# A six-stage transformer kernel: routing groups with a buffer place for every row, and expert rows gathered a chunk further ahead

**Profile.** The page is one execution under the profiler, slowest core; times in us unless marked ns, Lnnn a source line. Parts: engine busy times, 40 slices in busy tenths (PEclk is TensorE's granted clock), DMA queues, the critical chain, the costliest instruction groups (busy, mean ns, idle before and its releaser), DMA issues. The chain is left out here.

```text
span 1969.3 us, 23575 instructions
## 1 busy us (share of the span) xinstructions
PE 1255.7 (64%) x6114; PEld 935.0 (47%) x6177; DVE 1272.5 (65%) x4065; ACT 716.0 (36%) x1402; POOL 843.1 (43%) x843
## 2 busy tenths in 40 slices
PE   2209949999999939938777788930001000699998
PEld 2208827766676638826555564520001000477766
DVE  3315545677776634546777756659999988466765
ACT  1016723444444416725444454510000000255554
POOL 2465572122221134546565542016655565155554
PEclk9999968999898969979999998955555555699999
DMA  9013310000000003310000000940001001000000
GB/s 315 34 59 89 92 48 11 12 21 20 17 21 12 11 30 89 96 43 14 14 14 14 11 1 22 183 73 0 1 1 44 1 1 32 11 6 8 9 11 11
DMA packets 85250, 73.98 MB, mean 38 GB/s; under 512 B 18111, under 2 KB 78915, under 8 KB 83588
## 3 DMA queue, kind: packets, MB, share of 16 engines
q1 hardware_dynamic: 76932, 55.80, 11.2%
q0 software_dynamic: 8192, 16.79, 2.9%
HBM read 37.43 MB, written 35.13 MB: 37 GB/s over the span
## 5 line engine op out<-in xcount | busy, mean ns | idle before, releaser
L352 POOL TENSOR_TENSOR s_h_low<-s_hf,s_h_high 128x512 fp32r<-128x512 f32 (+1 forms) x288 | 352.2, 1229 | 377.5 <-ACT s_h_high L348 376.9
L1848 POOL DMA_INDIRECT slots_in<-s_queries,s_to_slot x128 | 127.6, 997 | 394.0 <-DVE s_to_slot L1798 358.4
L348 ACT CAST s_h_high<-s_hf 128x512 fp32r<-128x512 f32 (+1 forms) x288 | 170.4, 592 | 61.1 <-DVE s_hf L493 41.2
L561 ACT ACTIVATE s_ga<-bank 128x512 f32<-128x512 f32 x192 | 114.9, 599 | 172.5 <-PE bank L618 172.1
L1009 ACT ACTIVATE s_scratch<-bank,s_negm 128x128 f32<-128x128 f32 (+1 forms) x320 | 108.3, 409 | 161.6 <-DVE s_negm L1095 161.0
L616 PE MATMUL bank<-s_x_high,s_m_high 128*128 128x512 f32 x384 | 162.5, 423 | 0.0
L617 PE MATMUL bank<-s_x_low,s_m_high 128*128 128x512 f32 x384 | 156.4, 407 | 0.0
L618 PE MATMUL bank<-s_x_high,s_m_low 128*128 128x512 f32 x384 | 155.6, 405 | 0.0
L1371 PE MATMUL bank<-s_wo,s_scratch 128*128 128x128 f32 x64 | 12.8, 393 | 207.0 <-DMA s_scratch<-by_channel_o 207.0
L1860 POOL DMA_INDIRECT s_qS<-slots_out,s_of_slot x128 | 122.5, 957 | 43.3 <-issue 27.4
L886 PE MATMUL bank<-s_scratch 128*128 128x512 f32 x224 | 133.3, 680 | 0.9 <-ACT s_scratch L990 0.9
(11 more groups left out here) (283 smaller groups left out, 3474.1 us busy)
## 6 DMA issues: line engine op xcount, KB each, us to landing
s_qS<-slots_in SPq DMA_DIRECT2D x32, 256.0 KB, 3.1
slots_out<-s_ab_s SPq DMA_DIRECT2D x32, 256.0 KB, 2.4
slots_in<-s_hf SPq DMA_DIRECT2D x5, 1024.0 KB, 8.1
s_m_weights<-m_weights SPq DMA_DIRECT2D x3, 1024.0 KB, 15.1
s_m_weights<-m_weights SPq DMA_DIRECT2D x1, 2304.0 KB
s_x<-x SPq DMA_DIRECT2D x4, 512.0 KB, 6.1
slots_in<-s_queries,s_to_slot POOLq DMA_INDIRECT x128, 2.2
s_qS<-slots_in SPq DMA_DIRECT2D x16, 128.0 KB, 2.4
```

Of the source, the lines that this page charges most:

```text
L348: return copy(high, whole)
L352: return eng.tensor_tensor(low, whole, high.bitcast(F32), ALU.subtract)
L561: nc.scalar.activation(ga[:, j % 2, :], A[j % 2][:], mix.func).then_inc(q.ga_ready, 1)
L1848: nc.gpsimd.indirect_dma_start(slots_in, bass.IndirectOffsetOnAxis(to_slot[:, t, k:k + 1], 0), xn_ring[:, m % NRING, t % TPC, :], None).th ...
```

**Starting point.**

| | before |
|---|---|
| median of 3 runs | 1968.95 us (1967.32 to 1971.0) |
| profiled execution, its own time | 1971.15 us |
| its span in the profile | 1969.3 us |
| busy: PE / DVE / ACT / POOL | 64% / 65% / 36% / 43% |
| PE busy, 50 to 100 us and 150 to 200 us | 11.99 us and 50.00 us |
| POOL busy, 50 to 100 us and 100 to 150 us | 24.10 us and 30.63 us |

**Reference program.**

```python
def _L0_ffn_ref(hidden_states, Wg, W1, W2):      # E = 8 experts, K = 2, cap = 1280 slots each
    logits = x @ Wg.T
    top_v, top_i = jax.lax.top_k(logits, K)
    gates = jax.nn.softmax(top_v, axis=-1)
    ...
    pos = jnp.cumsum(onehot, axis=0) - 1
    ...
    exp_batches = jnp.zeros((E, cap, d), x.dtype).at[flat_e, pos_safe].set(x[tok], mode='drop')
    h = jnp.einsum('ecd,edf->ecf', exp_batches, W1)
    inp, gate = jnp.split(h, 2, axis=-1)
    h = jax.nn.gelu(inp, approximate=False) * gate
    exp_out = jnp.einsum('eci,eid->ecd', h, W2)
    gathered = exp_out[flat_e, jnp.minimum(pos_safe, cap - 1)]
    ...
x = x + 0.5 * _L0_ffn_ref(_layernorm(x, axis=-1), L0_ffn_Wg, L0_ffn_W1, L0_ffn_W2)   # stage 0
x = x + _L0_attn_ref(_layernorm(x, axis=-1), ...)                                    # stage 1
x = x + 0.5 * _L0_ffn_ref(_layernorm(x, axis=-1), L0_ffn_Wg, L0_ffn_W1, L0_ffn_W2)   # stage 2
x = x + 0.5 * _L1_ffn_ref(_layernorm(x, axis=-1), L1_ffn_w12, ...)                   # stage 3
x = x + _L1_attn_ref(_layernorm(x, axis=-1), L1_attn_Wq, ...)                        # stage 4, a recurrent scan
x = x + 0.5 * _L1_ffn_ref(_layernorm(x, axis=-1), L1_ffn_w12, ...)                   # stage 5
```

**Patch.**

1. In stage 0, the statistics, the layer norm and the normalized rows are now made group by group of eight tiles, each group as soon as its load of x is there, instead of all 32 tiles before the first group.
2. The buffer of normalized rows has a place for each of the eight chunks instead of four; one semaphore counts all scatters. The copy of the transposed rows for the router moves to another buffer, as the larger buffer covers its old place.
3. In stage 3 the ring of gathered rows has four places instead of two. Chunk 0 gathers for chunks 2 and 3, and chunk n from 1 on gathers for chunk n+3.
4. From chunk 1 on, the adding of the gathered rows moves from blocks 9 and 10 to blocks 1 and 2, their statistics to block 3, the norm's steps to blocks 4, 5 and 7. In chunk 0 they stay where they were.

```diff
@@ -181,12 +181,6 @@
...
-            if s == 0:
-                for k in range(XLOADS):
-                    v.wait_ge(loaded[k], 16)
-                    for t in range(k * TILES // XLOADS, (k + 1) * TILES // XLOADS):
-                        ins = tile_stats(t)
-                    ins.then_inc(stats_done[0], CHUNKS // XLOADS)
             v.wait_ge(stats_done[s], end_t // TPC)
@@ -266,7 +260,7 @@
...
-            return s > 0 and "sparse" in (plan[s - 1][0], plan[s][0])
+            return "sparse" in (plan[s - 1][0], plan[s][0])
@@ -446,6 +440,8 @@
...
+        HOOKS = ((9, 10, 10, 11, 11, None), (1, 2, 3, 4, 5, 7))
+
@@ -495,17 +491,20 @@
...
                         next_stats(n - 1)
-                    if by_chunk(s) and j == 0 and not first and not last:
+                    if by_chunk(s) and j == 0 and n == 1:
                         chunk_norm_end(v, norm, (n + 1,))
...
                     if by_chunk(s) and n + 2 < CHUNKS:
-                        if j in (9, 10):
-                            combine(v, s - 1, sparse_sems, 1, n + 2, j - 9)
-                        if j == 10:
+                        at = HOOKS[0] if first else HOOKS[1]
+                        if j in at[0:2]:
+                            combine(v, s - 1, sparse_sems, 1, n + 2, at.index(j))
+                        if j == at[2]:
                             combined_stats(v, s - 1, n + 2)
-                        if j == 11:
+                        if j == at[3]:
                             chunk_norm_begin(v, norm, (n + 2,), ((stats_done[s], n + 3),))
+                        if j == at[5]:
+                            chunk_norm_end(v, norm, (n + 2,))
@@ -567,7 +566,7 @@
...
                         prep(steps[j], n + 1, 1 - par)
-                    if by_chunk(s) and n + 2 < CHUNKS and j == 11:
+                    if by_chunk(s) and n + 2 < CHUNKS and j == HOOKS[0 if first else 1][4]:
                         chunk_norm_scalar(act, norm, (n + 2,))
@@ -598,11 +597,16 @@
...
                         x_low_part(n + 1, 1 - par)
-                    if by_chunk(s) and n + 2 < CHUNKS and j < 2 * TPC:
-                        gather_rows(g_, s - 1, sparse_sems, 1, n + 2, j)
+                    if by_chunk(s) and j < 2 * TPC:
+                        m = n + 2 if first else n + 3
+                        if m < CHUNKS:
+                            gather_rows(g_, s - 1, sparse_sems, 1, m, j)
+                    elif by_chunk(s) and first:
+                        for i in range(2):
+                            gather_rows(g_, s - 1, sparse_sems, 1, n + 3, 2 * (j - 2 * TPC) + i)
             if by_chunk(s):
-                for m in range(NTAKEN):
+                for m in range(2):
                     for i in range(2 * TPC):
@@ -1671,8 +1675,16 @@
...
         GROUPS = TILES // GT
-        NTAKEN = 2
-        taken = qS[:].rearrange("p t x -> p (t x)").rearrange("p (m t k d) -> p m t k d", m=NTAKEN, t=TPC, k=2)
+        halves_of = lambda a: a[:, 0:2 * 2 * CHUNK].rearrange("p (m t k d) -> p m t k d", m=2, t=TPC, k=2)
+        taken_even = halves_of(qS[:].rearrange("p t x -> p (t x)"))
+        taken_odd = halves_of(prod1[:].rearrange("p t g d e -> p (t g d e)"))
+        RINGS = (2, 4)
+
+        def taken(r, m):
+
+            k = m % RINGS[r]
+            return (taken_even if k < 2 else taken_odd)[:, k % 2]
+
@@ -1684,8 +1696,9 @@
...
         picked_b, picked_sum = sb("picked_b", [P, GT, E], BF16), sb("picked_sum", [P, E, 1])
-        NRING = 4
-        xn_ring = queries[:, 0:NRING * CHUNK].rearrange("p (m t d) -> p m t d", m=NRING, t=TPC)
+        NRING = CHUNKS
+        xn_ring = queries[:].rearrange("p (m t d) -> p m t d", m=NRING, t=TPC)
+        route_xf = ab_s[:].rearrange("p w g t -> p (w g t)").rearrange("p (k c) -> p k c", k=2)
         slots_in = nc.dram_tensor("slots_in", (SLOTS + 2 * TOKENS, D), F32, kind="Internal").ap()
@@ -1733,12 +1746,11 @@
...
-            uses = (c0 + m) // NRING
-            if uses:
-                v.wait_ge(q.scattered[m % NRING], 16 * 2 * TPC * uses)
+            if c0:
+                v.wait_ge(q.scattered, 16 * 2 * TILES)
             for j in range(TPC):
                 t = m * TPC + j
-                ins = nc.vector.tensor_scalar(xn_ring[:, m % NRING, j, :], x[:, t, :], rstd[:, t, :], shift[:, t, :], ALU.mult, ALU.add)
+                ins = nc.vector.tensor_scalar(xn_ring[:, m, j, :], x[:, t, :], rstd[:, t, :], shift[:, t, :], ALU.mult, ALU.add)
             ins.then_inc(q.xn_ready, 1)
@@ -1805,14 +1817,14 @@
...
             for j in range(TPC):
-                ins = pe.transpose(turned[:, j * P:(j + 1) * P], xn_ring[:, m % NRING, j, :], ident[:])
+                ins = pe.transpose(turned[:, j * P:(j + 1) * P], xn_ring[:, m, j, :], ident[:])
             ins.then_inc(q.xT_ready, 1)
...
             for j in range(TPC):
-                ins = pe.matmul(out[:, at + j * E:at + (j + 1) * E], xf[:, m % 2, j * P:(j + 1) * P], mix0.wr[:], start=True, stop=True)
+                ins = pe.matmul(out[:, at + j * E:at + (j + 1) * E], route_xf[:, m % 2, j * P:(j + 1) * P], mix0.wr[:], start=True, stop=True)
             ins.then_inc(q.logits_ready, 1)
@@ -1846,7 +1858,7 @@
...
                     nc.gpsimd.indirect_dma_start(slots_in, bass.IndirectOffsetOnAxis(to_slot[:, t, k:k + 1], 0),
-                                                 xn_ring[:, m % NRING, t % TPC, :], None).then_inc(q.scattered[m % NRING], 16)
+                                                 xn_ring[:, m, t % TPC, :], None).then_inc(q.scattered, 16)
@@ -1854,21 +1866,23 @@
...
                         g_.wait_ge(q.rows_stored[k], 16 * (NP // 2) * (r + 1))
-                if m >= NTAKEN:
-                    g_.wait_ge(x_done[s + 1], m + 1 - NTAKEN)
+                if m >= RINGS[r]:
+                    g_.wait_ge(x_done[s + 1], m + 1 - RINGS[r])
             j, k = i // 2, i % 2
-            nc.gpsimd.indirect_dma_start(taken[:, m % NTAKEN, j, k, :], None, slots_out,
-                                         bass.IndirectOffsetOnAxis(of_slot[:, m * TPC + j, k:k + 1], 0)).then_inc(q.gathered[m % NTAKEN], 16)
+            nc.gpsimd.indirect_dma_start(taken(r, m)[:, j, k, :], None, slots_out,
+                                         bass.IndirectOffsetOnAxis(of_slot[:, m * TPC + j, k:k + 1], 0)).then_inc(q.gathered[m % RINGS[r]], 16)
...
             if k == 0:
-                v.wait_ge(q.gathered[m % NTAKEN], 16 * 2 * TPC * ((r * CHUNKS + m) // NTAKEN + 1))
+                ring = m % RINGS[r]
+                earlier = CHUNKS // RINGS[0] if r and ring < RINGS[0] else 0
+                v.wait_ge(q.gathered[ring], 16 * 2 * TPC * (earlier + m // RINGS[r] + 1))
             else:
...
                 t = m * TPC + j
-                ins = nc.vector.scalar_tensor_tensor(out=x[:, t, :], in0=taken[:, m % NTAKEN, j, k, :], scalar=share[:, t, k:k + 1],
+                ins = nc.vector.scalar_tensor_tensor(out=x[:, t, :], in0=taken(r, m)[:, j, k, :], scalar=share[:, t, k:k + 1],
                                                      in1=x[:, t, :], op0=ALU.mult, op1=ALU.add)
@@ -1888,25 +1902,35 @@
...
         def routing_vector(v, s, q):
-            for m in range(2):
-                route_rows(v, q, 0, m)
+            def rows_of(g):
+                v.wait_ge(loaded[g], 16)
+                for t in range(g * GT, (g + 1) * GT):
+                    ins = tile_stats(t)
+                ins.then_inc(stats_done[0], CHUNKS // XLOADS)
+                norm_vector(v, s, norm, g * GT, (g + 1) * GT)
+                for m in (2 * g, 2 * g + 1):
+                    route_rows(v, q, 0, m)
+
+            rows_of(0)
             for g in range(GROUPS):
                 if g + 1 < GROUPS:
-                    for m in (2 * g + 2, 2 * g + 3):
-                        route_rows(v, q, 0, m)
+                    rows_of(g + 1)
                 for step in ROUTE_STEPS:
...
         def routing_scalar(act, s, q):
-            for m in range(4):
-                route_copy(act, q, 0, m, XT[m % 2])
+            def copies(g):
+                norm_scalar(act, norm, g * GT, (g + 1) * GT)
+                for m in (2 * g, 2 * g + 1):
+                    route_copy(act, q, 0, m, XT[m % 2])
+
+            copies(0)
             for g in range(GROUPS):
+                if g + 1 < GROUPS:
+                    copies(g + 1)
                 route_tanh(act, q, 0, g, GT)
-                for m in (2 * g + 4, 2 * g + 5):
-                    if m < CHUNKS:
-                        route_copy(act, q, 0, m, XT[m % 2])
             for k in range(3):
@@ -2103,8 +2127,7 @@
...
-            for k in range(NRING):
-                sp.wait_ge(q.scattered[k], 16 * 2 * TILES // NRING * (r + 1))
+            sp.wait_ge(q.scattered, 16 * 2 * TILES * (r + 1))
             for n in range(5):
```

(6 more changed lines are left out.)

**Outcome.**

| | before | after |
|---|---|---|
| median | 1969.97 us (1967.32 to 1971.09, 4 runs) | 1901.67 us (1901.24 to 1905.91, 4 runs) |
| profiled execution, span | 1969.3 us | 1899.5 us |
| busy PE / DVE / ACT / POOL | 64 / 65 / 36 / 43% | 66 / 66 / 38 / 44% |

The account below looks back on a forecast made before the run. The prediction took GpSimd's scatters in stage 0's routing and stage 3's chunks, with TensorE waiting for normalized rows, as the bounds: 1969 - 31 - 36 = 1902 us, 8 in 10 within 1884 to 1926 us.

Parts of the forecast that it names:

- 31 us: Routing of stage 0: three scatter waits gone (28 us) plus an earlier first scatter (3 us), all counted in the total.
- 36 us net: Stage 3: 40 us saved in chunks 1 to 5, less 4 us lost in chunk 0.
- Three waits of 9.3 us gone, 28 us: Stage 0 routing: with a place for every row, the 64 scatters run back to back, saving 28 us.
- an estimated 3 us: Stage 0 routing: normalizing eight tiles first brings the first scatter forward from 36.3 us by 3 us.
- Nothing else holds the experts: After stage 0's routing: no other limit delays the experts, so all 31 us count.
- the feared stretching of the scatters: Stage 0, part of the slower case (1976 us, chance 0.02): VectorE's work stretches scatters from 1.26 to 1.8 us each.
- 34 us: Stage 3, chunks 1 to 5: each chunk takes 34 us instead of 42 us, 8 us saved.
- the sum of 40 us: Stage 3: 8 us saved in each of chunks 1 to 5, 40 us together.
- The mechanism given for it: Stage 3: TensorE waits 5.9 us a chunk for normalized rows, as ScalarE waits 4.7 us for the variance behind late adding.
- The crowded blocks 4 to 7: Stage 3, part of the slower case (1976 us, chance 0.02): these blocks stall the routed experts as long as the norm did.
- Much of the lower clock goes: Stage 3: moving the work removes the stall and much of the clock loss, 0.88 against 1.00 in stage 5.
- Chunk 0 ... 4 us lost: Stage 3, chunk 0: it keeps its stall and has 16 gathers instead of eight on GpSimd, 4 us lost.

**Why the total was right and two of its terms were not.**

The main cause of the measured outcome is in the first L1 loop. The gathered rows' adding and their norm stood at the end of each chunk, and TensorE idled 10.7 us of each 42.2 us chunk, 5.8 us of it for the normalized rows. At their new place it idles 3.0 us of 34.4 us. The stretch in which this happens became 41.7 us shorter. Chunks 1 to 5 together, measured from TensorE's transposes for one chunk to those for the next, in one profiled execution of each kernel:

| kernel | chunks 1 to 5 | TensorE idle in them | median of the kernel |
|---|---|---|---|
| before | 213.2 us | 52.9 us | 1969.97 us |
| changed | 173.2 us | 13.9 us | 1901.67 us |
| changed, but adding and norm at their old place | 213.4 us | 51.1 us | 1944.67 us |
| changed, but the norm at its old place | 185.1 us | 28.4 us | 1917.11 us |
| changed, but both in blocks 5 to 11 | 195.0 us | 41.1 us | 1920.40 us |

The second cause is the routing: with that part alone the kernel took 1949.86 us, 24 us less than before, as the scatters no longer wait for a buffer place.

- **The forecast total, 1902 us, was met at 1901.67 us, but by errors that cancel, which is luck.** The routing was put at 31 us and gave 23.6 us, 7 us too few. Stage 3 was put at 36 us net, and what the routing doesn't explain is 46 us: chunk 0 came out 6 us better than forecast, and 4 us came behind the loop.
- **"Three waits of 9.3 us gone, 28 us": the number of waits was wrong.** The mechanism was right. The size of one wait was read from the trace and multiplied by three gaps between four groups, without looking at the other gaps. The waits before later groups came to 18.7 us in all, two of them, and the third gap did not exist: VectorE writes the rows of the next group ahead of routing the current one, so group 3's rows were written before group 2 was routed, and after that nothing was left to wait for. In the kernel with eight buffer places and nothing else changed the first scatter stayed at 36.4 us, and these places alone brought the expert rows 18.3 us forward.
- **The earlier first scatter, "an estimated 3 us", measured 4.7 us** (36.3 to 31.6 us), with the statistics of 16 tiles ahead of the first routing (two groups, 3.3 us of VectorE) instead of all 32 (6.3 us).
- **"Nothing else holds the experts" held, and the feared stretching of the scatters by VectorE's work, from 1.26 to 1.8 us each, did not come.** The 64 scatters took 82.7 us, 1.31 us apart on average, as before without its waits. The 23.6 us at the first load of expert rows are still 24.1 us at the start of stage 3.
- **The later chunks of the L1 loop: "34 us" was right in a settled chunk (34.4 us), and so was the sum of 40 us over chunks 1 to 5.** They saved 4.5, 8.9, 7.8, 8.7 and 10.0 us, together 39.9 us. They were less even than thought: the first ran at a granted clock of 0.83 and took 38.0 us, and the last, which has no gathers on GpSimd, took 32.1 us at 1.00. The forecast's 132 matmuls a chunk are 136 by the lines of the trace; at its rate of 156 in 50 us these make 43.6 us for a chunk of before, where 42.1 to 43.3 us were measured.
- **The mechanism given for it was incomplete.** The forecast named the wait for normalized rows behind ScalarE's wait for the variance; that wait was 5.8 us of the 7.7 us gained in a chunk. The rest is mostly two waits, 1.5 and 1.0 us, for gate work of VectorE that stood behind the old adding. With the adding early and the norm left late, the chunk took 37.2 us; so the norm's own place is worth 2.8 us and the adding's 4.9 us. With everything put in blocks 5 to 11, ahead of the next chunk's norm, TensorE had no wait for normalized rows at all and still took 38.9 us a chunk. The light blocks 1 to 3, which the forecast did name, matter as much as the earliness. The adding is not quicker there: its eight adds took 4.1 us a chunk instead of 3.3 us, but TensorE waited for none of them. The crowded blocks 4 to 7, feared to cost as much as the old norm, cost 0.7 us more than before in their longest wait (2.5 us).
- **"Much of the lower clock goes" was wrong for a settled chunk.** The granted clock was 0.94 in a chunk of before and 0.95 in one of after, and TensorE was busy 31.5 and 31.4 us. All 7.7 us were idle time. Over chunks 1 to 5 the clock was 0.92 before and 0.93 after, and the busy time fell by 0.9 us of 160.3 us. The 0.88 that the forecast took for a chunk came from a 50 us window that holds one chunk and parts of its neighbours.
- **"Chunk 0 ... 4 us lost" was wrong in sign.** It took 38.4 us instead of 40.2 us, although GpSimd was busy 31.2 us of it. TensorE's idle time was 7.7 us, 2.0 us less than before, with 4.8 us instead of 5.9 us for the norm. The gathers, counted as a loss, are what made it shorter: with them moved ahead and the adding and norm put back it took 38.1 us, and in the three kernels with the old gathers 40.1 to 40.4 us. VectorE's first adding (1.14 us instead of 2.14 us) and its normalized rows (1.12 us instead of 2.08 us) no longer fell beside a subtraction of GpSimd, which had the extra gathers to issue; that this is the reason is read from the timelines.
- **4.0 us more came behind the loop, none of it forecast**: 2.5 us from the transposes for chunk 7 to the start of stage 5 and 1.5 us inside stage 5. The 2.5 us go with a clock spell: in the first 33 us of that stretch TensorE was granted 0.92 before and 1.00 after, and got through 143 matmuls instead of 131 in the same busy time. The kernel with all of it in blocks 5 to 11 shows the same (1.00, and 3.0 us less than before), those with the norm left late lie between 1.0 us less and 0.8 us more. The 1.5 us in stage 5, which has no changed code, are no effect of stage 3: with the routing part or the buffer places alone stage 5 was 1.9 and 1.8 us shorter too. Why is open.

**What to carry to other kernels.**

Work that an engine does for the next chunk costs what stands behind it in its queue. A square root of 0.2 us held ScalarE for 7.5 us because its input came late and two table loads surround it. Give such work a chunk of lead, and then place it by the load of the engines block by block: early is not enough if the block is full. Before blaming an engine for a wait, compare when its instruction began with when the wait ended.

Before multiplying one wait by a count, list every occurrence; a buffer ring stops mattering once the last user has its place, so there can be fewer waits than gaps between groups. And check a sum term by term even when its total comes true.

**What the runs showed of the hardware.**

**VectorE's adding took twice as long beside GpSimd's subtractions.** In the kernel before, four adds (two SBUF tensors in, one out) at 1000.81 us took 1.13 us, and the four at 995.33 us took 2.21 us. Timelines of the two engines around the slow ones and the fast ones:

```profile
995.33 2.21 DVE L1871 SCALAR_TENSOR_TENSOR s_x<-s_qS,s_share,s_x 128x128 f32<-128x128 f32 x4
...
999.65 1.25 DVE L427 CAST s_g_b<-s_r_r 128x32 bf16<-128x32 f32 x1
1000.81 1.13 DVE L1871 SCALAR_TENSOR_TENSOR s_x<-s_qS,s_share,s_x 128x128 f32<-128x128 f32 x4
```

```profile
995.58 1.28 POOL L352 TENSOR_TENSOR s_h_low<-s_hf,s_h_high 128x512 fp32r<-128x512 f32 x1 [0.68 <-ACT s_h_high L348]
999.59 1.27 POOL L352 TENSOR_TENSOR s_h_low<-s_hf,s_h_high 128x512 fp32r<-128x512 f32 x1 [2.73 <-ACT s_h_high L348]
```

The slow group began before GpSimd's subtraction of 1.28 us and is 1.08 us longer; the small cast (0.17 us at 998.77 us) ends when GpSimd's next subtraction does. Products with one input in PSUM (L493) did not lengthen: all 80 in stage 3 took 0.67 to 0.69 us. The Trainium skill, "SBUF — State Buffer", section "SBUF: two separate sides", says that VectorE with two SBUF inputs and a GpSimd instruction that reads SBUF take a shared port pair as an exclusive lock for a whole instruction; for the adds the trace agrees, with 1.08 us more for four. Chunk 0 shows the other side of it. The same four adds, before and with the changed gathers:

```profile
909.57 2.14 DVE L1871 SCALAR_TENSOR_TENSOR s_x<-s_qS,s_share,s_x 128x128 f32<-128x128 f32 x4
```

```profile
885.87 1.14 DVE L1885 SCALAR_TENSOR_TENSOR s_x<-s_prod,s_share,s_x 128x128 f32<-128x128 f32 x4 [0.25 <-DMA s_prod<-slots_out,s_of_slot]
```

Before, a subtraction of 1.29 us ran from 909.49 us; after, GpSimd was issuing gathers until 887.8 us and began its subtraction then. In the later chunks of the changed kernel the adding met subtractions again: beside two subtractions the second adding took 2.71 us.

**The same chunk ran 2 us apart, by the granted clock.** With the routing part alone, stage 3 is the code of before:

```profile
1034.30:1078.70 44.40, 34.30 (x137) 25.85 (x137) 30.02 (x73) 20.58 (x33) 24.46 (x22) 0.88 0.05 13
```

Idle time is 10.1 us, as before, but TensorE is busy 34.3 us at 0.88 where before had 31.5 us at 0.94. The spells at 1.2 GHz were 10.2 us a chunk there and 6.8 us in the kernel before. The kernel before has the effect within itself: its chunks 1 to 5 took 42.1 to 42.5 us at 0.94 or 0.95 and 43.1 to 43.3 us at 0.89 or 0.90, in turn, with the same idle time within 0.2 us and a spell of 6.8 us in each. In the first kind the clock fell 3.5 us ahead of the end of the wait for the rows (at 1008.1 us), in the second 1.4 us ahead (at 1052.4 us), so that more of the spell fell on work. Why it fell earlier or later is open. And with the work in blocks 5 to 11 TensorE idled 8.4 us a chunk in waits of at most 1.8 us and kept 1.00 in chunks 2 to 5, while the changed kernel idles 3.0 us, 2.5 us of it in one wait, and has 0.95. There the clock fell right behind that wait: it ended at 987.0 us, and from about 988 to 991 us TensorE ran at 1.2 GHz. So the sum of idle time alone does not tell the clock; that its division into waits does would fit these windows, but was not tested. The runs of the routing part alone spread over 8 us (1945.61 to 1953.96 us), so a few microseconds between two such kernels are not to be read as an effect of the code.
